# Two runs of whole-tensor stages rewritten as per-tile pipelines: experts' rows to the convolution's source rows, and the attention pass's end to the last feed-forward block

## What was changed

The first place becomes one stage, `join_experts`. The gathers and additions stay. After a tile's second addition VectorE takes its statistics, and after every fifth tile it normalises the group; TensorE transposes each normalised tile and multiplies the one before it with W1; ScalarE copies the transposes and writes the product times dinv, so that the whole-tensor product is gone; SyncE stores five tiles at a time. The stage of loads stays, without the table's store.

The second place becomes one stage, `finish`. SyncE fetches the table by groups; VectorE's `prepare` makes the end of the attention pass, the statistics and the normalisation for one group; GpSimd computes the inverse root as a power and adds the normalised tile to `x`. The feed-forward block is written out without a loop, with the transposes of tiles 5 to 24 and the token weights between its matmuls, and all 25 counts stand in the groups 2 to 4, nine at most in one. The result is kept in `acc` instead of `y`, with one addition a tile instead of two.

```diff
+        mean2, mean, gap, gap2, m2, var = (v[:, of] for v in (self.mean2, self.mean, self.gap, self.gap2, self.m2, self.var))
+        dve.tensor_tensor(mean2, st[:, :, 1], st[:, :, 4], ALU.add)
+        dve.tensor_tensor(m2, st[:, :, 2], st[:, :, 5], ALU.add)
+        link(dve.tensor_tensor(gap, st[:, :, 1], st[:, :, 4], ALU.subtract))
+        dve.tensor_scalar(mean, mean2, 0.5, None, ALU.mult)
+        link(dve.scalar_tensor_tensor(out=gap2, in0=gap, scalar=D / 4.0, in1=gap, op0=ALU.mult, op1=ALU.mult))
+        link(dve.tensor_tensor(var, gap2, m2, ALU.add))
+        dve.tensor_scalar(var, var, 1.0 / D, EPS, ALU.mult, ALU.add).then_inc(made, 1)
+
...
-def gather_experts(nc, x, slots, best, out_rows):
+def join_experts(nc, c, x, slots, best, out_rows, degree, dinv, w1, w1_in, xn, xnt, h1, table):
 
 
     depth = 4
...
+        @block.sync
+        def _(sp):
+            sp.dma_start(w1[:], w1_in).then_inc(loaded, 16)
+            for lo in range(0, NT, U):
+                sp.wait_ge(scaled, lo + U)
+                sp.dma_start(table[lo * P:(lo + U) * P].rearrange("(t p) d -> p t d", p=P), h1[:, lo:lo + U, :]).then_inc(stored, 16)
+            sp.wait_ge(stored, 16 * (NT // U))
...
+            def normalise(lo):
+                dve.wait_ge(stats, lo + U)
+                mo.variance(dve, link, lo, U, varied)
+                dve.wait_ge(deviated, lo // U + 1)
+                link(dve.reciprocal(mo.r0[:, lo:lo + U], mo.sd[:, lo:lo + U]))
+                mo.refine(dve, link, lo, U)
+                for t in range(lo, lo + U):
+                    dve.tensor_scalar(xn[:, t, :], x[:, t, :], mo.mean[:, t:t + 1], mo.rs[:, t:t + 1],
+                                      ALU.subtract, ALU.mult).then_inc(normed, 1)
+
+            dve.memset(h1[:, NT, :], 0.0).then_inc(cleared, 1)
...
             for t in range(NT):
                 dve.wait_ge(got[t % depth], 32 * (t // depth + 1))
                 for n in range(2):
...
                     dve.scalar_tensor_tensor(out=x[:, t, :], in0=y[:, t % depth, n, :], scalar=best[:, n, t:t + 1],
                                              in1=x[:, t, :], op0=ALU.mult, op1=ALU.add).then_inc(added, 1)
+                dve.wait_ge(added, 2 * t + 2)
+                dve.bn_stats(mo.st[:, t, :], x[:, t, :]).then_inc(stats, 1)
+                if t % U == U - 1:
+                    normalise(t - U + 1)
+
+        @block.tensor
+        def _(pe):
+            def multiply(t):
+                pe.wait_ge(kept, t + 1)
+                if t >= 3:
+                    pe.wait_ge(scaled, t - 2)
+                for k in range(DC):
+                    last = pe.matmul(prod[:, t % 3, 0:D], xnt[:, k, t * P:(t + 1) * P], w1[:, k, :], start=(k == 0), stop=(k == DC - 1))
+                last.then_inc(multiplied, 1)
+
+            pe.wait_ge(loaded, 16)
+            for t in range(NT):
+                pe.wait_ge(normed, t + 1)
+                if t >= 2:
+                    pe.wait_ge(kept, t - 1)
+                for k in range(DC):
+                    last = pe.transpose(turn[:, t % 2, k * P:(k + 1) * P], xn[:, t, k * P:(k + 1) * P], c.ident[:])
+                last.then_inc(turned, 1)
+                if t:
+                    multiply(t - 1)
+            multiply(NT - 1)
+
+        @block.scalar
+        def _(act):
+            def scale(t):
+                act.wait_ge(multiplied, t + 1)
+                act.activation(h1[:, t, :], prod[:, t % 3, 0:D], ACT.Identity, scale=dinv[:, t:t + 1]).then_inc(scaled, 1)
+
...
+            for t in range(NT):
+                if t % U == 0:
+                    act.wait_ge(varied, t // U + 1)
+                    act.activation(mo.sd[:, t:t + U], mo.var[:, t:t + U], ACT.Sqrt).then_inc(deviated, 1)
+                act.wait_ge(turned, t + 1)
+                for k in range(DC):
+                    last = act.copy(xnt[:, k, t * P:(t + 1) * P], turn[:, t % 2, k * P:(k + 1) * P])
+                last.then_inc(kept, 1)
+                if t:
+                    scale(t - 1)
+            scale(NT - 1)
...
-def source_table1(nc, h, degree, dinv, table):
-
...
-def finish_gat(nc, acc, table, degree, bias, x):
-
...
-def token_weights(nc, c, xnt, wr, br, wide, w):
+def finish(nc, c, acc, table, degree, bias, x, xnt, router, mlp_in, w, cnt, gate):
+
+
+    fb = 8
+    half = U * P // 2
+    points = fb + U
...
+    turn_at = {t - U + 3: t for t in range(U, 3 * U)}
+    turn_at.update({t + 1: t for t in range(3 * U, NT)})
+    wide_at = dict(zip((9, 11, 13, 18, 21, 25, 26), range(len(chunks))))
...
+    count_at = {}
+    slots_of = [j * points + v for j in (2, 3, 4) for v in (1, 2, 4, 5, 7, 8, 9, 10, 11)]
+    count_at.update(zip(slots_of, range(NT)))
+    assert len(count_at) == NT
...
+        @block.gpsimd
+        def _(pool):
...
+            for t in range(NT):
+                if t % U == 0:
+                    pool.wait_ge(varied, t // U + 1)
+                    pool.tensor_tensor(mo.r0[:, t:t + U], mo.var[:, t:t + U], minus_half[:], ALU.pow).then_inc(rooted, 1)
+                pool.wait_ge(normed, t + 1)
+                pool.tensor_tensor(x[:, t, :], x[:, t, :], slot[:, t % (2 * U), :], ALU.add).then_inc(blended, 1)
+            for q, (lo, hi) in enumerate(chunks):
+                tiles = min(4, NT - 4 * q)
+                pool.wait_ge(wide_kept, q + 1)
+                if q >= 2:
+                    pool.wait_ge(reduced, q - 1)
+                pool.tensor_tensor(diag[:, q % 2, 0:tiles], wide[:, lo:lo + tiles * P].rearrange("p (t q) -> p t q", q=P),
+                                   c.ident[:].unsqueeze(1).broadcast_to([P, tiles, P]), ALU.mult).then_inc(picked, 1)
 
...
+            def turn_tile(t):
+                pe.wait_ge(normed, t + 1)
+                if t:
+                    pe.wait_ge(kept, t)
...
+                    last = pe.transpose(turn[:, k * P:(k + 1) * P], slot[:, t % (2 * U), k * P:(k + 1) * P], c.ident[:])
+                last.then_inc(turned, 1)
...
+            def beside(s):
+                if s in turn_at:
+                    turn_tile(turn_at[s])
+                if s in wide_at:
+                    weigh_tokens(wide_at[s])
+
+            for t in range(U):
+                turn_tile(t)
+            pe.wait_ge(mlp_loaded, 64)
+            for j in range(NT // U):
+                pe.wait_ge(kept, (j + 1) * U)
+                for f in range(fb):
+                    v = j * fb + f
+                    if v >= 2:
+                        pe.wait_ge(shaped, v - 1)
...
+                    last.then_inc(up, 1)
+                    beside(j * points + f)
+                pe.wait_ge(shaped, (j + 1) * fb)
+                for u in range(U):
+                    t = j * U + u
+                    if t >= 2:
+                        pe.wait_ge(added, t - 1)
+                    for f in range(fb):
+                        last = pe.matmul(down_ps[:, t % 2, 0:D], hid[:, f, u * P:(u + 1) * P], w2[:, f, :], start=(f == 0), stop=(f == fb - 1))
+                    last.then_inc(down, 1)
+                    beside(j * points + fb + u)
 
...
+            def keep(t):
+                dve.wait_ge(down, t + 1)
+                dve.tensor_tensor(acc[:, t, 0:D], down_ps[:, t % 2, 0:D], b2[:], ALU.add).then_inc(added, 1)
+
+            def count(t):
+                if t == 0:
+                    dve.wait_ge(padded, 2)
+                    dve.wait_ge(wide_kept, len(chunks))
+                    for q in range(len(chunks)):
+                        tiles = min(4, NT - 4 * q)
+                        dve.wait_ge(picked, q + 1)
+                        dve.tensor_reduce(w[:, 4 * q:4 * q + tiles], diag[:, q % 2, 0:tiles], AX.X, ALU.add).then_inc(reduced, 1)
+                    dve.wait_ge(reduced, len(chunks))
+                else:
+                    dve.wait_ge(counted, t)
+                dve.tensor_scalar(above[:], wide[:], w[:, t:t + 1], 0.0, ALU.is_gt, ALU.add, accum_out=cnt[:, t:t + 1]).then_inc(counted, 1)
+
+            def prepare(g, *between):
+                of = [(u, g * U + u) for u in range(U)]
+                dve.wait_ge(fetched[g % 2], 16 * (g // 2 + 1))
+                for u, t in of:
+                    dve.scalar_tensor_tensor(out=h[:, g % 2, u, :], in0=h[:, g % 2, u, :], scalar=own2[:, t:t + 1], in1=acc[:, t, 0:D],
+                                             op0=ALU.mult, op1=ALU.add).then_inc(joined, 1)
+                for t in between[0:2]:
+                    keep(t)
+                for u, t in of:
+                    dve.wait_ge(joined, t + 1)
+                    dve.scalar_tensor_tensor(out=h[:, g % 2, u, :], in0=h[:, g % 2, u, :], scalar=inv[:, t:t + 1], in1=bias[:],
+                                             op0=ALU.mult, op1=ALU.add).then_inc(divided, 1)
+                for t in between[2:3]:
+                    keep(t)
+                for u, t in of:
+                    dve.wait_ge(divided, t + 1)
```

(58 more changed lines are left out.)

238 lines of the change are left out of this document (140 added, 98 removed).

## The computation

```python
# end of layer 0: for each token, its two experts' rows are added with their weights
x = x + shared(LN(x)) + sum_over_2(best * expert_rows)
# start of layer 1
xn = LN(x)
xw = xn @ W1                       # the convolution's source rows
deg = edges into the node + 1;  dinv = rsqrt(deg)
agg = segment_sum(xw[src] * dinv[src] * dinv[dst], dst)     # then the attention pass
# end of layer 1's attention pass: numerators and denominators are summed per node
gat = relu((own * rows + acc) / (den + own + 1e-16) + b2)
x = x + gat + mix(xn)
# last block, on xn = LN(x)
w = xn @ wr + br                   # a weight for each token
y = gelu_tanh(xn @ w1 + b1) @ w2 + b2
out = x + xn; for the 1561 tokens of the largest w also + y * w
```

## Where the time went without the edit

| what | us |
|---|---|
| median of three runs | 3395.73 |
| the profiled execution's own time | 3398.42 |
| its span | 3396.6 |
| TensorE busy | 2508.6 (74%) |
| VectorE busy | 1446.0 (43%) |
| GpSimd busy | 1355.0 (40%) |
| ScalarE busy | 1072.7 (32%) |

### Its profile

How to read it: one execution, slowest core, us unless ns; L and a number is a source line. 1 busy time by engine, 2 the same in 40 slices (tenths; PEclk the granted TensorE clock), 3 DMA queues, 4 the chain that set the end, 5 groups by cost and what they waited for, 6 DMA issues and landing times. The chain is left out here.

```text
span 3396.6 us, 45988 instructions
## 1 busy us (share of the span) xinstructions
PE 2508.6 (74%) x12282; PEld 1864.0 (55%) x12282; DVE 1446.0 (43%) x3260; ACT 1072.7 (32%) x2760; POOL 1355.0 (40%) x1347
## 2 busy tenths in 40 slices
PE   2499936768668989999944688776655977771796
PEld 2366514545446768888833454553444766551575
DVE  4664425656573100000025112322477655556465
ACT  1022224444433112223302444344202644440321
POOL 1012267777710500000041677777141777771200
PEclk7599967787777999999976899885656999995898
DMA  5035544444400215566531533333093333332001
GB/s 177 20 134 166 164 119 114 116 115 113 114 24 27 78 59 174 187 192 195 184 104 36 155 106 105 105 106 101 31 300 111 100 101 102 102 103 88 0 0 38
DMA packets 240910, 370.66 MB, mean 109 GB/s; under 512 B 65012, under 2 KB 170945, under 8 KB 240708
## 3 DMA queue, kind: packets, MB, share of 16 engines
q0 software_dynamic: 63632, 179.42, 18.2%
q1 hardware_dynamic: 147566, 157.81, 14.7%
q10 hardware_dynamic: 29510, 31.06, 2.6%
HBM read 306.56 MB, written 61.61 MB: 108 GB/s over the span
## 5 line engine op out<-in xcount | busy, mean ns | idle before, releaser
L1059 POOL DMA_INDIRECT ag_rows<-rows,e_bsrc x392 | 392.8, 1002 | 248.3 <-SPq L1070 113.2
L1277 POOL DMA_INDIRECT at_rows<-values,e_brow x392 | 392.6, 1002 | 144.1 <-issue 95.4
L2417 POOL DMA_INDIRECT cm_rows<-rows,e_bsrc x392 | 371.3, 947 | 195.4 <-issue 84.4
L2497 PE MATMUL cm_part<-cm_rows,cm_one 128*128 x880 | 275.4, 455 | 98.0 <-SPq L2424 72.8
L1353 PE MATMUL at_part<-at_msg,x 128*128 128x265 f32 x880 | 282.3, 469 | 79.4 <-DVE at_msg L1508 46.5
L1084 PE MATMUL banks<-ag_msg,ag_one 128*128 128x258 f32 x880 | 242.8, 411 | 101.6 <-issue 51.9
L2497 PEld LDWEIGHTS cm_part<-cm_rows,cm_one 128*128 128x128 f32 x880 | 181.0, 222 | 180.8 <-issue 156.9
L1943 POOL DMA_INDIRECT y_y<-expert_out,slots x50 | 47.4, 947 | 581.2 <-PEq L72 566.3
L1353 PEld LDWEIGHTS at_part<-at_msg,x 128*128 128x128 f32 x880 | 187.2, 229 | 153.1 <-DVE at_msg L1508 70.9
L2618 DVE TENSOR_TENSOR h<-h,cm_part 128x256 f32 x220 | 92.5, 420 | 397.3 <-PE cm_part L2497 396.6
L1084 PEld LDWEIGHTS banks<-ag_msg,ag_one 128*128 128x128 f32 x880 | 167.6, 201 | 161.7 <-issue 73.7
(11 more groups left out here) (571 smaller groups left out, 4306.0 us busy)
## 6 DMA issues: line engine op xcount, KB each, us to landing
x_w<-in_L_ffn_W1p SPq DMA_DIRECT2D x32, 1024.0 KB
x_w<-in_L_ffn_W2p SPq DMA_DIRECT2D x32, 1024.0 KB
values<-p_hv ACTq DMA_DIRECT2D x25, 1088.0 KB
p_brow<-local_row SPq DMA_DIRECT2D x44, 320.0 KB, 3.6
xn_acc<-local_row SPq DMA_DIRECT2D x44, 320.0 KB
xn_acc<-low_row SPq DMA_DIRECT2D x49, 256.0 KB, 4.7
expert_in<-z_z POOLq DMA_DIRECT2D x8, 1024.0 KB
x_xr<-expert_in SPq DMA_DIRECT2D x32, 256.0 KB, 2.7
```

The source lines that it names most:

```text
L1059: pool.indirect_dma_start(rows[:, b % slots, k, :], None, table, bass.IndirectOffsetOnAxis(index[:, k, b:b + 1], 0)).then_inc(gathered[b % ...
L1277: pool.indirect_dma_start(rows[:, b % RING, k, :], None, table, bass.IndirectOffsetOnAxis(e.block_row[:, k, b:b + 1], 0)).then_inc(gathere ...
L2417: pool.indirect_dma_start(rows[:, b % SLOTS, k, :], None, table, bass.IndirectOffsetOnAxis(e.block_src[:, k, b:b + 1], 0)).then_inc(gather ...
L2497: last = pe.matmul(part[:, n % 3, 0:D], one[:, n // U % 2, k, u, :], rows[:, bass.ds(at[u] % SLOTS, 1), k, :].squeeze(1), start=(k == 0), ...
```

## A guess before measuring

Two stretches were taken as bound by chains of whole-tensor stages. Savings of 54.9 us (join) and 63.5 us (finish), 118.4 together, from 3398.42 gave 3280.0 profiled, 3277.3 as median, forecast 3278 us; own range 3266 to 3292, wider range 3264 to 3302.

## On the chip

Faster: a run takes 3.6% less time than it did.

The changed kernel takes **3273.49 us** (median of 8 executions, 3269.22 to 3277.94). The kernel before took 3394.99 us beside it (8 executions, 3390.42 to 3399.78). The ratio is 0.9642, with a 95% interval of 0.9632 to 0.9653. A second measurement, of five executions, gave 0.9632 (0.9619 to 0.9646). The forecast was 3278, with a range of 3264 to 3302.

The account below looks back on a forecast made before the run.

Parts of the forecast that it names:

- Gathers at 1.25 us, VectorE inside their pace: In the join, ten gathers take 12.5 us a group and keep that pace, as VectorE's group work takes 11.6.
- The join's tail: Join's end, from tile 20 reaching TensorE to the last scale: about 9.5 us, bounds 6 to 14.
- The step on the clock: In the join's tail, TensorE starts at 1.2 GHz: two to three products at 2.2 us, the others at 1.2.
- The head of the last part: From the table's fetch through first-group preparation and five tiles' transposes: the feed-forward block starts at 3105.6 instead of 3187.27.
- the root: In the last part's head, the first group's power on GpSimd, 128x5, takes 0.6 us, range 0 to 3.
- The block's length: Last feed-forward block: 35.65 us a group, lengthened by low clock, transposes and token weights; groups 0 and 1 last 45.4 and 46.1.
- The third group: Last block's group 2: VectorE's counts delay emptying of PSUM banks, so TensorE loses 4.2 us; count 0 starts at 3206.5.
- The span's end moves one for one with the two savings.: Whole kernel: the join's 54.9 us and the last part's 63.5 us shorten the profiled span in full, 118.4 together.
- Rival 1: Last part: GpSimd's 25 adds and VectorE's fused passes block each other, 13.7 us of VectorE's time, 3292 us; chance 0.08.
- Rival 2: Join: VectorE's 25 normalisations hold up the gathers' issue, 10 us, giving 3288 us; chance 0.07.
- Rival 3: Last part: TensorE's transposes wait until VectorE has prepared all five groups, putting 50 us back, 3327 us; chance 0.03.
- Rival 4: Last block: TensorE's clock stays at 1.2 GHz, about 176 us more, 3454 us; chance 0.02.

Follow-up runs that it names:

- the five edits: Loads inside the join, ten added matmuls, first root on ScalarE, four banks, one count fewer, on the changed kernel; together 3255.58 us, 0.9586 of the kernel before.

## Review

### Why the prediction was right, and where it was not

The forecast was 4.5 us above the 3273.49 measured. Of this, 2.3 us are the two savings (118.4 forecast, 120.7 in the traces) and 1.4 the base: rounding up, and a median of the kernel before that came out 0.7 lower than the one subtracted from. The rest is 0.8.

**Gathers at 1.25 us, VectorE inside their pace.** Nearly: most are 1.25 apart, some ten are 1.37, and the last sum comes 66.6 us after the first gather, not 65.1. The sum had no term for this.

**The join's tail.** Tile 20 reaches TensorE 3.3 us after the last sum (3.6 foreseen), the tail is 9.46 (9.5), store and stage end 4.25 (1.9 + 2.35), the loads' stage 5.47 (5.5). The part saved 54.0 us, 54.9 foreseen, and the difference is the gathers, less half a microsecond of small gains behind them. The step on the clock is shown by the runs with added matmuls: the low level is worth 2.4 us there.

**The head of the last part.** The fetch lands 4.45 us after its issue (4.6 foreseen), and the first tile's normalisation ends 15.4 us after it (15.5). Inside this the root was mis-sized: 0.6 was taken, 1.24 measured from the power's start to the refinement's, and 0.85 goes when ScalarE does it. The fused passes, 5.6 instead of 6.0, hid that. Five tiles through one bank took 6.4 (6.8), and the run with four banks shows that the bank sets it.

**The block's length.** Groups 0 and 1 took 43.8 and 44.5 us, 45.4 and 46.1 foreseen. The mis-sized term is the transposes: a tile's two cost 0.22 us between dense matmuls, not 0.36, over twenty tiles 2.8 us. That is nearly the whole miss of this part.

**The third group.** Count 0 started 10.2 us after the group (9.4 foreseen), the counts are 3.59 apart (3.72), and TensorE lost 4.2 by the forecast and 4.5 (40.6 against 36.1) by the run with one count fewer. The size holds, but not the split, so that the total came out near is in part luck. The forecast took 2.9 for the first wait and 1.25 for sums that come a little later at each tile. The trace has 2.57 and then 1.8 at a granted clock that fell after the wait, a cost that the sum had no term for. The part saved 66.7 us, 63.5 foreseen.

**"The span's end moves one for one with the two savings."** This step failed in the changed kernel's own trace. The savings are 120.7 us and the span fell by 125.1: 8.15 from a stretch that the change does not touch, less 3.8 ahead of it. On the timed median, 121.5, it is off by less than 1 us: the profiled execution of before was 3.4 us above its kernel's median. The traces with the new join put the scatter of that stretch at 8 us from chip to chip and kernel to kernel; what the join itself adds is open, 1.4 us on the one chip that can be compared.

**Rival 1**, the engines block each other in the last part, was priced at 13.7 us of VectorE's time if it came in full, and given 0.08. The blocking is there with 9.5 us, in the very place where I had argued it away: "the adds of a group come while VectorE normalises, with one big input, and the first group has none." The first group has it, in 2.93 us for five. What kept the forecast whole is VectorE's time in hand, of which the path pays 0.8. **Rival 2**, VectorE holds up the gathers: they lost 1.5 us instead of 10, and not by the normalisations that it named; that VectorE's other passes do it is suggested by where the slow gathers stand, and no more. The argument against it, that 0.41 us for 256 columns is no faster than a read from PSUM, was no sign: in the last part the same operation, 0.41 us alone, is held up by GpSimd's additions. Rival 3 did not come about: transposes between matmuls waited for nothing. Rival 4 did not either: in the block the clock rose 5.4 us after the first matmul.

### What to carry to other kernels

A chain of whole-tensor stages is worth cutting into per-tile pipelines even where no engine is busy. What is left on the path is the last tile's way through, so look there next for the clock, the number of banks and a stage that only loads. When one engine serves two queues of work, such as sums that free a bank and counts that are due later, count how much of the long work stands ahead of the first short one; a single count moved gave 4.5 us in its group. And read a wait of TensorE together with the row behind it: 2.57 us stood as idle and another 1.8 in matmuls at the lower clock. Before a difference between two profiles is given to a change, compare the chip, and the profiled execution with its kernel's median: here they were worth up to 5 and 3.4 us, as much as the larger edits.

### What the hardware showed that I had not expected

- VectorE's one-input fp32 operations over 256 columns were slowed at least as much as its two-input ones by GpSimd's additions: a normalisation 409 ns alone and 809 beside them, a copy 0.29 and 0.81 us (with and without the additions, one trace each). GpSimd's addition itself took 721 to 912 ns.
- GpSimd's power of 128x5 by 128x5 took 1.18 to 1.21 us; ScalarE's root of the same took 0.21.
- The granted clock stayed at 1.00 through 0.64 us without work, but 2.57 us without work in the middle of dense matmuls were followed by 0.73 on average over the next 6.4 us, and 5.08 us without work, in the join, by 0.50, where it had been 1.00 ahead of them. The short wait cost 1.8 us on top of itself.
- A stretch of 1200 us whose code does not change lay anywhere within 8 us in the traces with the new join, more than any of the five edits gave by itself. Its mean was 1197.9, 1195.9 and 1193.7 us on three chips, on which the kernel before took 3401.11, 3398.48 and 3396.34 us.
